# Layer 3's second context: loaded and summed one phase earlier, later sums held behind VectorE's key splits

## Chip, cores, metric

One NeuronCore of a Trainium2 chip runs the whole program. The metric is the device time of one execution in microseconds (us). The core's engines run side by side and meet through semaphores: PE is TensorE (matmuls), PEld its weight loads, DVE is VectorE, ACT is ScalarE, POOL is GpSimd, SP is SyncE (here it only issues DMAs).

## The reference

Four layers of cross attention run one after the other on `x` (8 batches x 100 tokens x 512) with a context `ctx_2048` (8 x 361 x 512). Only the fourth, L3, is touched. Per batch it computes

```python
q = hidden_state @ Wq + bq                 # 32 heads of 16
k = encoder_hidden_state @ Wk + bk         # 8 key heads of 16, each shared by 4 query heads
v = encoder_hidden_state @ Wv + bv
scores = einsum('bkgld,bksd->bkgls', q, k) * scale + encoder_attention_mask
attn = softmax(scores)
out = einsum('bkgls,bksd->bkgld', attn, v) @ Wo + bo
x = layernorm(out + hidden_state) * gamma + beta
```

## The kernel before

Layer 3 has two phases, with a barrier of all engines between them. `layer3_queries` (line 3137 on) transposes the tokens of all batches, projects the queries, and prepares batch 0: its context, keys, values and the first two of four query spreads. `layer3_attention` runs 8 batches x 32 heads, one slot of a loop for each head; the order on every engine is written out by hand and waits are explicit.

The work around the change belongs to `Batch3`. Its buffers for context, keys, values, mask and spread queries are double (batch `b` uses number `b % 2`), but the two halves of a context as they come from memory, `cT_parts` (hi and lo), are single.

- `load_context` (L3054): two DMAs of 722 KB in all, issued by SP, which bring the two halves of batch `b`'s transposed context.
- `sum_context` (L3061): one GpSimd addition of the halves into `cT[b % 2]`, 128 x 1444 elements. It waits for the load; SP waits for it (`cT_summed`) before it overwrites the halves.
- `spread_queries` (L3071): GpSimd, three operations for each of four pairs `m`, which write `q_heads`; the scores of a batch need them (`headed`).
- `project_keys` (L3082) and `project_values` (L3091): TensorE, for batch `b+1` in the slots of batch `b`. The key projection stands at slots 10 to 13 and waits for `cT_summed`; the value projection stands at slots 17 to 26.
- `stack_lo` (L3117): VectorE, four operations a batch at slots 20, 22, 24 and 26. Each subtracts the rounded keys from the keys (both in SBUF, the on-chip memory) and counts up `lo_stacked`.
- `copy_values` (L3126): VectorE at slots 27 and 29, adds a bias (SBUF) to the projected values (PSUM, the matmul result memory).

In every slot TensorE computes `scores` of head h (L3414) and transposes the probabilities of head h-4 (`turned`, L3422); VectorE adds the mask and finds the maximum (`probs`, L3538) and copies odd heads' transposes (`probsT`, L3545), ScalarE takes the exponential (L3476). At some slots TensorE also multiplies probabilities by values (`att`, L3437) and by ones (L3440); the first of these in a batch is at slot 22.

Of the kernel before, what the change touches and what calls it, by code (L numbers as in the profile page):

```python
# [899 lines left out]
def load_features(sp, dst, src, sem):  # L900

    sp.dma_start(dst[:], src.rearrange("(k p) n -> p k n", p=P)).then_inc(sem, 16)
# [2232 lines left out]
def layer3_queries(nc, k, ins, ctx, queries, batch):  # L3135

    with ExitStack() as own:
# [12 lines left out]
        @block.sync  # L3150
        def _(sp):
            load_features(sp, Wq, ins["L3_xattn_Wq"], loaded)
            batch.load_context(sp, k, 0)
            load_features(sp, batch.Wk, ins["L3_xattn_Wk"], batch.loaded)
            load_features(sp, batch.Wv, ins["L3_xattn_Wv"], batch.loaded)
            sp.dma_start(batch.v_bias[:], ins["L3_xattn_bv"].partition_broadcast(P)).then_inc(batch.loaded, 16)
            sp.wait_ge(batch.padded, 1)
            batch.load_mask(sp, ins, 0)
            sp.wait_ge(batch.mask_loaded[0], 16)

        @block.gpsimd
        def _(pool):
            k.sems.clear_ended(pool)
            for s in range(2):
                pool.memset(batch.values[s][:], 0.0)
                pool.memset(batch.cT[s][:, :, S:N3], 0.0)
                pool.memset(batch.keys[s][:, :, N3:EVEN3].bitcast(F32), 0.0)
                last = pool.memset(batch.mask_add[s][:, S:N3], MASKED)
            last.then_inc(batch.padded, 1)
            batch.sum_context(pool, 0)  # L3170
            pool.wait_ge(batch.rows_ready, 1)
            tiles.wait_out(pool, "q", range(Q3))
            for m in range(EARLY3):
                batch.spread_queries(pool, queries, 0, m)
# [77 lines left out]
def layer3_attention(nc, k, ins, ctx, queries, batch, attT, later, out):  # L3252

    BLOCKS = 3
    PAIRS = KV3 // 2
# [29 lines left out]
    with ExitStack() as own:  # L3285
# [8 lines left out]
        mask_add, mask_loaded, headed = batch.mask_add, batch.mask_loaded, batch.headed  # L3294
# [42 lines left out]
        @block.sync  # L3337
        def _(sp):
            for b in range(1, B):
                sp.wait_ge(batch.cT_summed, b)  # L3340
                batch.load_context(sp, k, b)
                if b >= 2:
                    sp.wait_ge(shifted, H3 * (b - 1))
                batch.load_mask(sp, ins, b)
            later.load(sp, ins)
            for b in range(B):
                sp.wait_ge(out_offset, b + 1)
                sp.dma_start(out[b], k.X[:, b, :]).then_inc(stored, 16)
            sp.wait_ge(stored, 16 * B)

        @block.gpsimd
        def _(pool):
            k.sems.clear_ended(pool)
            pool.memset(ones[:, 0, 0:DH3], 1.0)
            pool.memset(ones[:, 0, DH3:R], 0.0)
            pool.memset(ones[:, 1, 0:DH3], 0.0)
            pool.memset(ones[:, 1, DH3:R], 1.0).then_inc(ones_ready, 1)
            for m in range(EARLY3, PAIRS):
                batch.spread_queries(pool, queries, 0, m)
            for b in range(1, B):  # L3360
                if b >= 2:
                    pool.wait_ge(batch.values_done, b - 1)
                pool.wait_ge(headed, BLOCKS * PAIRS * b)
                batch.sum_context(pool, b)
                if b >= 2:
                    pool.wait_ge(scored, H3 * (b - 1))
                for m in range(PAIRS):
                    batch.spread_queries(pool, queries, b, m)
            pool.wait_ge(headed, BLOCKS * PAIRS * B)
            pool.wait_ge(later.loaded, LOADS * 16)  # L3370
            for b in range(B):
                pool.tensor_tensor(k.X[:, b, :], k.X[:, b, :], later.rows["bo"][:], ALU.add).then_inc(residual, 1)
            for b in range(B):
                x, one = k.X[:, b, :], slice(b, b + 1)
                pool.wait_ge(out_variance, b + 1)
                pool.tensor_tensor(stats.inverse[:, one], stats.shifted[:, one], k.minus_half[0:L, 0:1], ALU.pow
                                   ).then_inc(out_powered, 1)
                pool.wait_ge(out_powered, b + 1)
                pool.tensor_scalar(shift[:, one], stats.mean_var[:, b, 0:1], stats.inverse[:, one], -1.0, ALU.mult, ALU.mult
                                   ).then_inc(out_inverted, 1)  # L3380
                if b < LAST:
                    pool.wait_ge(out_normed, b + 1)
                    pool.tensor_tensor(x, x, later.rows["gamma"][:], ALU.mult).then_inc(out_scaled, 1)
                    pool.wait_ge(out_scaled, b + 1)
                else:
                    pool.wait_ge(out_scaled_dve, 1)
                pool.tensor_tensor(x, x, later.rows["beta"][:], ALU.add).then_inc(out_offset, 1)
# [244 lines left out]
```

## Time and profile before

| what | us |
|---|---|
| median of 3 runs | 3355.74 |
| lowest and highest of them | 3352.78, 3358.25 |
| profiled execution, its own time | 3359.38 |
| span that its profile covers | 3357.6 |
| layer 3, query phase, first and last TensorE work | 2963.55 to 3000.02 |
| layer 3, attention, first TensorE work | 3002.84 |

The profile is of one execution; times in its rows count from the start of the span. The profiled execution took 3.64 us more than the median of the three runs. TensorE's clock has two levels, 2.4 GHz (the profile writes 1.00) and 1.2 GHz (0.50), and the profile's rows say which was granted.

### The profile page before, as it was taken

Reading aid. Unit: us, or ns where it says so; the run is one execution under the profiler, and the core shown is the slowest. Engines: PE = TensorE matmul, PEld = TensorE weight load, DVE = VectorE, ACT = ScalarE, POOL = GpSimd, SP = SyncE. Lnnn points to the kernel's source line nnn. Section 1 sums busy time; section 2 is a strip of 40 time slices with the busy share of each in tenths; the row PEclk is TensorE's granted clock in tenths of the full one; section 3 lists DMA queues with packets and bytes.
Section 4 is the critical chain, followed back from the end, with each engine's and each line's share of the span. In section 5 each row is a group of like instructions: output and inputs, shape, how many; then the busy total and the mean of one; then the engine's idle time right before and its main releaser. Section 6 shows DMA issues by size and latency. Waiting matters only on the chain. (4 is left out here: it accounts for less than half of the span.)

```text
span 3357.6 us, 48225 instructions
## 1 busy us (share of the span) xinstructions
PE 3045.8 (91%) x17461; PEld 2572.7 (77%) x17461; DVE 1929.2 (57%) x3925; ACT 1497.4 (45%) x3444; POOL 889.5 (26%) x924
## 2 busy tenths in 40 slices
PE   5999898888879789999999988999999996989997
PEld 4777598574534689989999888998999986965663
DVE  2444542539952666675565766657556555237785
ACT  2444442330111344455544644445544463336773
POOL 0222400326621311141010431104101042036553
PEclk9999999989989899999999999999999998988999
DMA  4231020110010410124110241112411023021110
GB/s 127 66 100 40 26 76 1 49 29 0 0 38 0 123 59 28 47 67 131 41 50 24 80 140 44 43 31 70 130 40 54 20 83 97 7 76 40 40 42 20
DMA packets 131966, 182.78 MB, mean 54 GB/s; under 512 B 17743, under 2 KB 99548, under 8 KB 131740
## 3 DMA queue, kind: packets, MB, share of 16 engines
q1 hardware_dynamic: 119012, 143.96, 14.0%
q0 software_dynamic: 12544, 35.77, 3.4%
q8 instruction: 140, 2.29, 0.3%
q14 instruction: 86, 0.70, 0.1%
q10 hardware_dynamic: 184, 0.05, 0.0%
HBM read 165.88 MB, written 13.86 MB: 54 GB/s over the span
## 5 line engine op out<-in xcount | busy, mean ns | idle before, releaser
L71 PE MATMUL l2a<-l_arena,l_arena 128*128 128x400 f32 (+2 forms) x1856 | 652.2, 351 | 40.3 <-DVE l_arena L2798 13.3
L73 PE MATMUL l2a<-l_arena,l_arena 128*128 128x400 f32 (+2 forms) x1856 | 633.1, 341 | 0.0
L72 PE MATMUL l2a<-l_arena,l_arena 128*128 128x400 f32 (+2 forms) x1856 | 632.5, 341 | 0.0
L71 PEld LDWEIGHTS l2a<-l_arena,l_arena 128*128 128x128 f32 (+1 forms) x1856 | 352.7, 190 | 63.2 <-issue 52.6
L72 PEld LDWEIGHTS l2a<-l_arena,l_arena 128*128 128x128 f32 (+1 forms) x1856 | 354.2, 191 | 2.7
L73 PEld LDWEIGHTS l2a<-l_arena,l_arena 128*128 128x128 f32 (+1 forms) x1856 | 352.4, 190 | 2.0
L2663 ACT ACTIVATE l_arena<-l2a 121x384 fp32r<-121x384 f32 (+1 forms) x208 | 99.6, 479 | 441.8 <-PE l2a L2438 441.8
L2458 PE MATMUL l2a<-l_arena,l_arena 121*128 121x384 f32 (+1 forms) x768 | 279.3, 364 | 3.2 <-DVE l_arena L2864 3.2
L2460 PE MATMUL l2a<-l_arena,l_arena 121*128 121x384 f32 (+1 forms) x768 | 263.9, 344 | 0.0
L2459 PE MATMUL l2a<-l_arena,l_arena 121*128 121x384 f32 (+1 forms) x768 | 263.3, 343 | 0.0
L2313 POOL DMA_DIRECT2D p_dram_layer<-l_arena x128 | 62.7, 495 | 725.2 <-DVE l_arena L2864 723.5
L2842 DVE TENSOR_REDUCE neg_max_layer<-l2a 128x1 f32<-128x362 f32 (+1 forms) x208 | 110.8, 533 | 202.5 <-PE l2a L73 196.2
L3476 ACT ACTIVATE probs<-probs,neg_max 100x363 f32<-100x363 f32 x256 | 151.5, 595 | 100.1 <-DVE neg_max L3538 96.8
L3538 DVE CUSTOM_DVE_ANT_0 probs<-scores,mask 100x363 f32<-100x363 f32 x256 | 133.9, 532 | 84.4 <-PE scores L3414 79.4
L2887 DVE TENSOR_TENSOR l_arena<-Qp_layer,l_arena 128x400 fp32r<-128x400 f32 x256 | 166.7, 712 | 19.6 <-ACT l_arena L2704 19.0
L432 POOL TENSOR_SCALAR probs<-probs,inverse 100x464 f32<-100x464 f32 x128 | 83.6, 653 | 299.2 <-DVE inverse L636 299.0
L2830 DVE TENSOR_TENSOR l_arena<-Qp_layer,l_arena 128x512 fp32r<-128x512 f32 (+1 forms) x208 | 139.1, 670 | 30.0 <-ACT l_arena L2622 30.0
L3422 PEld LDWEIGHTS turned<-ident,probs 100*121 100x121 f32 x768 | 120.6, 197 | 43.6 <-ACT probs L3476 24.1
L2458 PEld LDWEIGHTS l2a<-l_arena,l_arena 121*128 121x128 f32 x768 | 144.5, 188 | 6.0 <-DVE l_arena L2864 3.8
L2864 DVE TENSOR_TENSOR l_arena<-l2a,l_arena 121x384 fp32r<-121x384 f32 (+1 forms) x208 | 112.7, 542 | 62.8 <-ACT l_arena L2663 62.5
L3422 PE MATMUL turned<-ident,probs 100*121 100x100 f32 x768 | 129.6, 280 | 19.2 <-ACT probs L3476 13.0
L2459 PEld LDWEIGHTS l2a<-l_arena,l_arena 121*128 121x128 f32 x768 | 145.0, 189 | 2.2
(443 smaller groups left out, 7015.8 us busy)
## 6 DMA issues: line engine op xcount, KB each, us to landing
l_arena<-in_L_xattn_wq_dram SPq DMA_DIRECT2D x32, 512.0 KB, 3.5
l_arena<-in_L_xattn_wk_dram SPq DMA_DIRECT2D x32, 512.0 KB, 4.5
l_arena<-in_L_xattn_wv_dram SPq DMA_DIRECT2D x32, 512.0 KB, 3.6
l_arena<-in_L_xattn_wo_dram SPq DMA_DIRECT2D x64, 256.0 KB, 2.7
l_arena<-ctxT_hi POOLq DMA_DIRECT2D x16, 724.0 KB, 4.6
l_arena<-ctxT_lo POOLq DMA_DIRECT2D x16, 724.0 KB, 6.0
l0mlp_staged<-in_L_xattn_mlp_w_dram SPq DMA_DIRECT2D x16, 512.0 KB, 4.1
l2mlp_staged<-in_L_xattn_w_fc_dram SPq DMA_DIRECT2D x16, 512.0 KB, 4.5
```

Source lines behind the costliest of these rows:

```text
L71: pe.matmul(out, cut_a(a.hi), cut_b(b.hi), start=start, stop=False)
L72: pe.matmul(out, cut_a(a.hi), cut_b(b.lo), start=False, stop=False)
L73: return pe.matmul(out, cut_a(a.lo), cut_b(b.hi), start=False, stop=stop)
L2458: pe.matmul(out, c_hi[s][0:T2, n, rows], probsT.hi[0:T2, n, ring], start=(n == 0), stop=False)
L2459: pe.matmul(out, c_hi[s][0:T2, n, rows], probsT.lo[0:T2, n, ring], start=False, stop=False)
L2460: mm = pe.matmul(out, c_lo[s][0:T2, n, rows], probsT.hi[0:T2, n, ring], start=False, stop=(n == NT2 - 1))
L2830: dve.tensor_tensor(Qt[i % 2].lo[:, :, 0:n], Qp[:, :, c, rows], Qt[i % 2].hi[:, :, 0:n].bitcast(F32), ALU.subtract).then_inc(qt_lo, 1)
L2864: dve.tensor_tensor(probsT.lo[0:T2, :, cols], ps_t[i % 2][0:T2, 0:NT2 * P].rearrange("p (n l) -> p n l", l=P)[:, :, 0:n], probsT.hi[0:T2, ...
L2887: dve.tensor_tensor(u[h % 2].lo[:, t, :].rearrange("p (b q) -> p b q", q=L), head_columns(Qp, h)[:, t], u[h % 2].hi[:, t, :].bitcast(F32). ...
L3422: mm = pe.transpose(ps_turned[h % 2][0:T3, j * L:(j + 1) * L], probs[h % PROBS][:, j * T3:(j + 1) * T3], k.ident[0:L, 0:L])
L3476: act.activation(probs[h % PROBS][:], probs[h % PROBS][:], ACT.Exp, bias=neg_max[:, h % H3:h % H3 + 1], scale=-1.0).then_inc(exped, 1)
L3538: dve.tensor_tensor_reduce(probs[h % PROBS][:], ps_scores[h % SCORES][0:L, 0:N3], mask_add[b % 2][:], -1.0, 3e38, ALU.add, ALU.min, neg_ma ...
```

## The change

SP issues batch 1's context load in the query phase, once batch 0's sum is done. GpSimd adds it up there too, right behind batch 0's sum. In the attention phase, batch 1's load and sum are gone; for batches 2 to 7 GpSimd's wait for its own spreads (`headed`) now comes first, and a new wait for `lo_stacked` stands ahead of the sum: all four key splits of the batch before must be done.

```diff
@@ layer3_queries, sync
             batch.load_mask(sp, ins, 0)
+            sp.wait_ge(batch.cT_summed, 1)
+            batch.load_context(sp, k, 1)
             sp.wait_ge(batch.mask_loaded[0], 16)
@@ layer3_queries, gpsimd
             batch.sum_context(pool, 0)
             pool.wait_ge(batch.rows_ready, 1)
+            batch.sum_context(pool, 1)
             tiles.wait_out(pool, "q", range(Q3))
@@ layer3_attention, sync
             for b in range(1, B):
-                sp.wait_ge(batch.cT_summed, b)
-                batch.load_context(sp, k, b)
                 if b >= 2:
+                    sp.wait_ge(batch.cT_summed, b)
+                    batch.load_context(sp, k, b)
                     sp.wait_ge(shifted, H3 * (b - 1))
                 batch.load_mask(sp, ins, b)
@@ layer3_attention, gpsimd
             for b in range(1, B):
+                pool.wait_ge(headed, BLOCKS * PAIRS * b)
                 if b >= 2:
                     pool.wait_ge(batch.values_done, b - 1)
-                pool.wait_ge(headed, BLOCKS * PAIRS * b)
-                batch.sum_context(pool, b)
-                if b >= 2:
+                    pool.wait_ge(batch.lo_stacked, PAIRS * b)
+                    batch.sum_context(pool, b)
                     pool.wait_ge(scored, H3 * (b - 1))
                 for m in range(PAIRS):
                     batch.spread_queries(pool, queries, b, m)
```

On SP, at the end of the query phase (the branch L3137 ends it), the two loads of batch 1 stand ahead of the phase's end; before, they opened the attention phase.

```order
 L3057 DMA mask_0<-in_mask_Bx1xSxS_ff_dram 100x361
+L3054 DMA cT_hi<-ctxT_hi 128x4x361
+L3054 DMA cT_lo<-ctxT_lo 128x4x361
 L3137 UNCONDITIONAL_BRANCH
-L3337 UNCONDITIONAL_BRANCH
-L3054 DMA cT_hi<-ctxT_hi 128x4x361
-L3054 DMA cT_lo<-ctxT_lo 128x4x361
```

The load has moved across the barrier, and nothing else on SP has changed its place.

On GpSimd, in the query phase (L3137 is its end): first the rows of before, then those of the changed kernel. `cT_1` is batch 1's context, `q_heads_0` are batch 0's spread queries.

```order
 L3061 TENSOR_TENSOR cT_0<-cT_hi,cT_lo 128x4x361
 L3071 TENSOR_TENSOR q_heads_0<-queries_hi,head_rows 32x800 x2
 L3071 TENSOR_TENSOR q_heads_0<-queries_lo,head_rows 32x800
 L3071 TENSOR_TENSOR q_heads_0<-queries_hi,head_rows 32x800 x2
 L3071 TENSOR_TENSOR q_heads_0<-queries_lo,head_rows 32x800
 L3137 UNCONDITIONAL_BRANCH
```

```order
 L3061 TENSOR_TENSOR cT_0<-cT_hi,cT_lo 128x4x361
 L3061 TENSOR_TENSOR cT_1<-cT_hi,cT_lo 128x4x361
 L3071 TENSOR_TENSOR q_heads_0<-queries_hi,head_rows 32x800 x2
 L3071 TENSOR_TENSOR q_heads_0<-queries_lo,head_rows 32x800
 L3071 TENSOR_TENSOR q_heads_0<-queries_hi,head_rows 32x800 x2
 L3071 TENSOR_TENSOR q_heads_0<-queries_lo,head_rows 32x800
 L3137 UNCONDITIONAL_BRANCH
```

The sum of batch 1 has moved to a place behind batch 0's sum, so the spreads of batch 0's first two pairs queue behind one more load and one more sum; in the attention phase the row between the spreads of batch 0 and those of batch 1 is gone.

On GpSimd, in the attention phase, with waits: from batch 2's last spreads to batch 3's first, as it is for every later batch. Semaphores are shown by the name under which they were first used in the program: `l1c_filled` is `headed`, `l1o_keyed` is `cT_loaded`, `l1o_gated` is `values_done`, `l2ln1_dve_emptied` is `scored`, and `ln2_loaded` is `lo_stacked`.

```order
 L3071 TENSOR_TENSOR q_heads_0<-queries_hi,head_rows 32x800 [waits l1c_filled] x2
 L3071 TENSOR_TENSOR q_heads_0<-queries_lo,head_rows 32x800 [waits l1c_filled]
-L3061 TENSOR_TENSOR cT_1<-cT_hi,cT_lo 128x4x361 [waits l1o_keyed,l1c_filled,l1o_gated]
+L3061 TENSOR_TENSOR cT_1<-cT_hi,cT_lo 128x4x361 [waits ln2_loaded,l1o_keyed,l1o_gated,l1c_filled]
 L3071 TENSOR_TENSOR q_heads_1<-queries_hi,head_rows 32x800 [waits l1c_filled,l2ln1_dve_emptied]
 L3071 TENSOR_TENSOR q_heads_1<-queries_hi,head_rows 32x800 [waits l1c_filled]
```

The sum keeps its place in the queue between the spreads of two batches, and has one more wait.

## Rows read from the trace of the kernel before

**Rows 1.** The page's first line.
```profile
span 3357.6 us, 48225 instructions
```

**Rows 2.** Waits of layer 3: who waited for whom, total us, times, longest.
```profile
PE turned L3422 <- DVE probsT L3545: 4.2, 8, 2.5
PE work L3082 <- POOL cT L3061: 3.9, 1, 3.9
```

**Rows 3.** Chain that ended last, attention phase: start us, us, what.
```profile
3012.42 3.23 POOL cT L3061
...
3018.15 1.26 PE work L3082 x2
...
3021.42 0.64 PE work L3082 x2
...
3030.10 0.81 PE att L3437 x8
...
3035.68 3.60 DVE keys L3117
...
3076.19 0.81 PE att L3437 x8
...
3113.11 0.81 PE att L3437 x8
```

**Rows 4.** PE's instructions in order: start, us, line; idle before and its releaser.
```profile
3002.84 0.98 PE L3414 MATMUL scores<-keys,q_heads 96*100 96x364 f32 x3 [2.83 <-POOL ones L3357]
...
3015.69 1.58 PE L3082 MATMUL work<-cT,Wk 128*128 128x363 f32 x2 [3.93 <-POOL cT L3061]
...
3040.39 0.60 PE L3422 MATMUL turned<-ident,probs 100*121 100x100 f32 x3 [2.49 <-DVE probsT L3545]
```

**Rows 5.** Windows: us, busy time of PE, PEld, DVE, ACT, POOL; clock, DMA share, GB/s.
```profile
2977.50:2990.00 12.50, 12.50 (x44) 7.48 (x44) 1.90 (x3) 3.48 (x7) 4.20 (x3) 1.00 0.00 1
...
3016.00:3020.00 4.00, 4.00 (x12) 2.83 (x12) 1.27 (x4) 0.60 (x1) 3.84 (x3) 0.50 0.75 236
3041.00:3057.50 16.50, 16.50 (x76) 9.97 (x80) 8.90 (x33) 9.53 (x21) 12.88 (x9) 0.50 0.30 98
```

**Rows 6.** POOL's instructions in order, layer 3.
```profile
2973.85 3.23 POOL L3061 TENSOR_TENSOR cT<-cT_hi,cT_lo 128x1444 f32<-128x1444 f32 x1 [7.99 <-DMA cT_lo<-ctxT_lo]
2985.65 3.10 POOL L3071 TENSOR_TENSOR q_heads<-queries_hi,head_rows 32x800 fp32r<-32x800 f32 x2 [8.57 <-DVE queries_lo L3224]
...
2993.78 1.51 POOL L3071 TENSOR_TENSOR q_heads<-queries_lo,head_rows 32x800 fp32r<-32x800 f32 x1
...
3030.26 3.48 POOL L3071 TENSOR_TENSOR q_heads<-queries_hi,head_rows 32x800 fp32r<-32x800 f32 x2
...
3035.64 3.25 POOL L3061 TENSOR_TENSOR cT<-cT_hi,cT_lo 128x1444 f32<-128x1444 f32 x1
...
3063.13 3.25 POOL L3061 TENSOR_TENSOR cT<-cT_hi,cT_lo 128x1444 f32<-128x1444 f32 x1
3086.00 3.10 POOL L3071 TENSOR_TENSOR q_heads<-queries_hi,head_rows 32x800 fp32r<-32x800 f32 x2 [19.61 <-PE scores L3414]
```

**Rows 7.** DVE's instructions in order, layer 3.
```profile
2990.67 1.65 DVE L3117 TENSOR_TENSOR keys<-keysT,keys_hi 32x363 fp32r<-32x363 f32 x1
2992.35 0.88 DVE L3126 TENSOR_TENSOR values<-l3q_work,v_bias 121x64 f32<-121x64 f32 x6
...
3001.35 0.53 DVE L3117 TENSOR_TENSOR keys<-keysT,keys_hi 32x363 fp32r<-32x363 f32 x1
...
3033.31 0.82 DVE L3117 TENSOR_TENSOR keys<-keysT,keys_hi 32x363 fp32r<-32x363 f32 x1
...
3081.77 0.53 DVE L3117 TENSOR_TENSOR keys<-keysT,keys_hi 32x363 fp32r<-32x363 f32 x1
```

**Rows 8.** DMA issues on SP, then loads with KB and median us to landing.
```profile
3002.14 0.53 SPq L3054 DMA_DIRECT2D cT_hi<-ctxT_hi  x1
...
cT_lo<-ctxT_lo SPq DMA_DIRECT2D x5, 722.0 KB, 6.8
```

## Prediction

> **What bounds the kernel now.** The program runs through four layers in sequence, so a change in layer 3 is worth what it saves inside layer 3; the span before is 3357.6 us [rows 1]. I looked first at the waits of layer 3, then at the chain that ended last, then at the instructions of each engine where the chain leaves TensorE. In the waits two entries are of TensorE waiting for work that this change touches: 3.9 us, once, for GpSimd's sum of a context, and, within 4.2 us for VectorE's copies, one wait of 2.5 us [rows 2]. The chain shows both places. At 3012.42 it goes through the sum (3.23 us), with TensorE's key projection behind it at 3015.69 [rows 4]. At 3035.68 it goes through a key split on VectorE that took 3.60 us [rows 3].
>
> *First place.* GpSimd first finishes the spreads of batch 0 and only then adds up batch 1's context, so TensorE, in order, stands at slot 10 for 3.93 us, until 3015.69 [rows 4].
>
> *Second place.* The split at 3035.68 is the same operation that takes 0.53 us elsewhere [rows 3, 7]. GpSimd had begun its sum for batch 2 at 3035.64, 0.04 us earlier, and it ran 3.25 us, to 3038.89 [rows 6]; the split ended at 3039.28, 0.39 us later. The same pattern shows twice on a smaller scale: 1.65 us at 2990.67, and 0.82 us at 3033.31, where the spread that began the pair at 3030.26 ended at 3033.74 and the split at 3034.13 [rows 6, 7], again 0.39 us later. So the split waits until the running GpSimd operation has ended. VectorE's queue stood still for 3.07 us, TensorE for 2.49 us [rows 4], and the clock fell: in the 16.5 us from 3041.0 to 3057.5 TensorE was busy throughout and got 0.50, that is 1.2 GHz [rows 5].
>
> What the second place costs altogether is read from the chain. The first product with the values (slot 22) stands at 3030.10 in batch 0, at 3076.19 in batch 1, and at 3113.11 in batch 2 [rows 3]. The undisturbed period is 36.92 us, the disturbed one 46.09 us: 9.17 us lost.
>
> **The change, part by part.**
>
> *Load in the query phase.* Batch 0's sum ends at 2973.85 + 3.23 = 2977.08 [rows 6]. SP then issues two DMAs of about 0.6 us each; such a load lands 6.8 us after issue [rows 8], so at 2977.1 + 0.6 + 6.8 = 2984.5. From 2977.5 to 2990 the DMA share is 0.00 [rows 5], so it meets nothing. SP has nothing queued behind it but the mask's wait and the barrier.
>
> *Sum in the query phase.* It runs from 2984.5 to 2987.8. The spreads behind it ran from 2985.65 (after a wait for VectorE) to 2993.78 + 1.51 = 2995.29 [rows 6]; they move by 2.1 us, to 2997.4. The phase ends with VectorE's split at 3001.35 + 0.53 = 3001.88 [rows 7]. Cover left: 4.5 us, so the cost is nothing. If the load took more than 11 us instead of 6.8, each microsecond above that would delay the barrier.
>
> *Load and sum leave the attention phase.* SP's load of batch 1 at 3002.14 [rows 8] is replaced by batch 2's, earlier than needed. GpSimd starts batch 1's spreads at 3012.42 instead of 3015.65, and TensorE goes on at slot 10 at once, at 3011.76 instead of 3015.69: 3.93 us less [rows 4]. Against that stands the clock. It was 0.50 there before and after the wait (3016 to 3020 [rows 5]), and a projection step took 1.26 us at 3018.15 and 0.64 us at 3021.42 [rows 3]. If the clock comes back at the same point of the work, nothing is lost; if it comes back at the same time, about two steps more run slowly, 2 x 0.62 = 1.2 us. I take the middle: 3.93 - 0.6 = 3.3 us.
>
> *Next in line at that place:* scores from slot 12 on need batch 0's last spreads, done at 3012.42 as now; TensorE reaches slot 12 about 3 us after 3011.76. No new wait.
>
> *The new wait for `lo_stacked`.* Batch 1's twelve spreads took 3035.64 - 3015.65 = 20.0 us [rows 6], so they now end near 3032.4. The last split, at 3035.68 before, moves by 3.3 us, to 3032.4 as well, so sum 2 starts near 3033 and ends near 3036. Queued behind it are only batch 2's spreads, which wait for batch 0's last scores anyway, and SP's load of batch 3, which stands there too. In later batches the sum moves from 3063.13 to behind the split at 3081.77 + 0.53; it ends near 3085.6, while the spreads behind it begin at 3086.00, after a wait of 19.61 us for the scores [rows 6, 7]. That wait covers it; without it a sum would cost GpSimd 3.25 us, and a batch's spreads (20.0 us) have a period of 36.92 us to finish.
>
> *What is left of the collisions.* The four splits of batch 1 now all fall into the spreads, which are shorter than the sum. A split is held for 0 to 1.12 us there (1.65 - 0.53; 0.29 in the other case) [rows 7]. Of 3.07 us of holding, TensorE felt 2.49, so about 0.58 us is absorbed. Four splits cost between 0 and 4 x (1.12 - 0.58) = 2.2 us; held 0.47 us on the average of 0, 0.29 and 1.12, most cost nothing. I take 0.5 us. So of 9.17 us, 8.7 come back.
>
> **Sum.** 3.3 + 8.7 = 12.0 us. Against the profiled execution's own 3359.4 us that gives 3347.4. The median of the runs is 3.6 us lower than that execution; I do not subtract it again. The second stall hangs on GpSimd's lead of 0.04 us, so some runs will have had less of it, which may be the very difference: 3355.7 less 3.3 and about half of 8.7 gives 3348. I say 3347.
>
> **The rivals.** A change of under 0.2% (6.7 us) can hardly be told from none by a measurement of this kernel; that puts the border at 3349.0.
>
> *Only the first stall was there in most runs.* If VectorE's split usually came first, or the clock usually kept its level over 2.49 us, the second place is worth 0 to 2.5 us. Then 3355.7 - 3.3 = 3352.4, or 3350 with the stall alone. For it: the 0.04 us, and a profiled time above all three runs. Against it: GpSimd's and VectorE's order here both start from the same barrier, so the meeting should recur.
>
> *Spreads instead of the sum.* The splits fall into twelve spreads in a row; if each were held 1.12 us and the delays left TensorE idle long enough for the clock to fall again, 2.2 us and the slow stretch (9.17 - 2.49 = 6.7 us) would return: 3347.4 + 8.9 = 3356, no change. Against it: the splits meet batch 1's spreads in the trace too, ahead of the sum, and the one shown, at 3033.31, lost 0.29 us [rows 7].
>
> *The clock returns earlier.* Without the idle 3.93 us it could be back before the projections: 2.5 steps x 0.62 = 1.6 us more for them and about as much for the heads between, 3344. The trace speaks against it: 16.5 us of unbroken work at 0.50 [rows 5]. The Trainium skill, "TensorE: Matmul & The Clock Gate", section "What's actually happening", says that throttled is the default and activity releases it; by that rule this earlier return would be the likely case, and the trace does not bear it out.
>
> *Slower.* The later sums (six, batches 2 to 7) now run where VectorE adds the values' bias (slots 27 and 29). If those were held as a split is, each batch would stand still for up to 3.07 us, 9.17 with the clock: 6 x 9.17 - 12.0 = 43 us slower, 3402. It decides from 12.0 / 6 = 2.0 us a batch. Against it: six such additions took 0.88 us at 2992.35, amid the spreads, 0.15 us each [rows 7]. The Trainium skill, "SBUF — State Buffer", section "Who interferes with whom", says that a VectorE instruction with two SBUF inputs contends with a GpSimd one that reads SBUF, and one with a single SBUF input outside the two-port modes does not. By that rule the addition, with one input in PSUM, goes free and the key split does not; the trace agrees with both (0.88 us for six, 3.60 us for one).
>
> *The change doesn't do what it says:* a load later than 2989 would carry the stall to the barrier. The empty DMA queues speak against it; no change in time then.
>
> **How the numbers follow.** Both stalls gone: 0.55, with a range of its own of 3343 to 3350. Only the first: 0.22 (3350 to 3354). Spreads hold the splits: 0.08. Earlier clock: 0.08 (3344). Slower: 0.05. Late load: 0.02. The likeliest case gives 3347; from 3342 to 3354 the first, second and fourth lie inside, and what is left out is below 0.2. Faster by over 0.2% holds 0.49 of the first case, 0.05 of the second, and 0.08 of the fourth: 0.62. Slower: 0.05 and a little for the third: 0.06. Same: the rest, 0.32.
>
> **What would show it.** Sum 1 near 2985 and the barrier where it was, relative to layer 3's start. No wait of TensorE for a sum. The first product with values about 23.9 us after the first scores (27.2 before), the next one 37 to 38 us later (46.1 before). No split above 1.65 us, the later sums about 3 us ahead of each batch's spreads, and additions of the values' bias as short as now. I am wrong if the clock is 0.50 for long after slot 26 of batch 0, if the splits of batch 1 are held by about 1 us each, or if the later periods grow beyond 36.92 us.

## The result and the profile after

The changed kernel takes 3348.13 us (median of 20 runs, 3342.18 to 3354.14), the kernel before 3356.61 us in the runs taken beside it (20 runs, 3349.31 to 3370.26). The ratio is 0.9976, 95% interval 0.9968 to 0.9984: faster by 8 us, with 5.4 to 10.7 us inside the interval. The profiled execution took 3346.04 us, with a span of 3344.2 us against 3357.6 [rows 1].

The code below the edits has moved down by three lines: L3414 is now L3417, L3437 is L3440.

Waits of layer 3 after (who waited for whom, total us, times, longest). The wait of TensorE for a sum [rows 2] is gone; GpSimd waits instead, for the key splits and for the two loads of the query phase.

```profile
POOL cT L3061 <- DVE keys L3117: 73.5, 6, 14.9
...
POOL cT L3061 <- DMA cT_lo<-ctxT_lo: 14.7, 2, 7.9
```

GpSimd's instructions after, in order of time.

```profile
2982.65 3.24 POOL L3061 TENSOR_TENSOR cT<-cT_hi,cT_lo 128x1444 f32<-128x1444 f32 x1 [6.76 <-DMA cT_lo<-ctxT_lo]
2985.84 3.10 POOL L3071 TENSOR_TENSOR q_heads<-queries_hi,head_rows 32x800 fp32r<-32x800 f32 x2
...
3030.68 3.28 POOL L3061 TENSOR_TENSOR cT<-cT_hi,cT_lo 128x1444 f32<-128x1444 f32 x1 [0.82 <-DVE keys L3117]
...
3067.55 3.27 POOL L3061 TENSOR_TENSOR cT<-cT_hi,cT_lo 128x1444 f32<-128x1444 f32 x1 [14.47 <-DVE keys L3117]
3071.01 3.10 POOL L3071 TENSOR_TENSOR q_heads<-queries_hi,head_rows 32x800 fp32r<-32x800 f32 x2 [0.19 <-PE scores L3417]
```

Batch 1's sum now stands at 2982.65, and batch 2's is released by a split. Batch 3's (3067.55) ends at 3070.82, 0.19 us before the spreads behind it may start, so it fits as it did not have to before [rows 6].

TensorE's instructions after, in order of time, at the marks of [rows 3, 4].

```profile
3000.47 2.52 PE L3417 MATMUL scores<-keys,q_heads 96*100 96x364 f32 x5 [2.83 <-POOL ones L3360]
...
3009.39 1.46 PE L3082 MATMUL work<-cT,Wk 128*128 128x363 f32 x2
...
3023.39 0.88 PE L3440 MATMUL att<-probsT,values 121*32 121x400 f32 x8
...
3061.14 0.88 PE L3440 MATMUL att<-probsT,values 121*32 121x400 f32 x8
...
3098.06 0.88 PE L3440 MATMUL att<-probsT,values 121*32 121x400 f32 x8
```

The key projection at 3009.39 has no wait. From the first scores to the first product with values it is 22.92 us; before, from 3002.84 [rows 4] to that product's row, it was 27.2 us: 4.3 us less. From there to the next product it is 37.75 us instead of 46.09, 8.3 us less, and then 36.92 us, the undisturbed period. The two products before:

```profile
3030.03 0.88 PE L3437 MATMUL att<-probsT,values 121*32 121x400 f32 x8
...
3076.12 0.88 PE L3437 MATMUL att<-probsT,values 121*32 121x400 f32 x8
```

Windows after (us, busy time of PE, PEld, DVE, ACT, POOL, granted clock, DMA share, GB/s).

```profile
3003.50:3013.00 9.50, 9.38 (x34) 7.50 (x33) 5.62 (x20) 6.06 (x13) 8.96 (x7) 0.50 0.28 97
3014.00:3060.00 46.00, 42.62 (x313) 28.76 (x311) 37.30 (x120) 35.25 (x75) 36.58 (x23) 1.00 0.11 36
```

The clock is low only at the start, and then at 1.00 through the stretch in which it was 0.50 for 16.5 us [rows 5].

VectorE's key splits after: the four of batch 1, then the last of batch 2 with the additions of the values' bias behind it.

```profile
3021.62 1.52 DVE L3117 TENSOR_TENSOR keys<-keysT,keys_hi 32x363 fp32r<-32x363 f32 x1
...
3024.58 0.53 DVE L3117 TENSOR_TENSOR keys<-keysT,keys_hi 32x363 fp32r<-32x363 f32 x1
...
3026.66 1.81 DVE L3117 TENSOR_TENSOR keys<-keysT,keys_hi 32x363 fp32r<-32x363 f32 x1
...
3029.91 0.53 DVE L3117 TENSOR_TENSOR keys<-keysT,keys_hi 32x363 fp32r<-32x363 f32 x1
...
3066.79 0.53 DVE L3117 TENSOR_TENSOR keys<-keysT,keys_hi 32x363 fp32r<-32x363 f32 x1
3068.19 0.48 DVE L3126 TENSOR_TENSOR values<-work,v_bias 121x64 f32<-121x64 f32 x3
3069.89 0.48 DVE L3126 TENSOR_TENSOR values<-work,v_bias 121x64 f32<-121x64 f32 x3
```

Two of batch 1's splits are held, by 0.99 and 1.28 us; none takes 3.60 us. Both triples of bias additions lie inside the sum (3067.55 to 3070.82) and take 0.48 us each; before they took 0.47 to 0.48.

The two profiled executions differ by 13.4 us, more than the runs. The two places of the change give 4.3 + 8.3 = 12.6 us, but 1.6 us of that is lost again behind them, most of it in the last period between such products, 49.75 us instead of 48.74. From the first scores to the end of the span the layer takes 343.8 us instead of 354.7, 11.0 us less. The other 2.4 us come from ahead of the first scores.

### The profile page after: what moved, and what is told of

It is laid out like the page before. It is cut to its first block and busy times, and to the rows that moved or that the text cites. A ratio compares the mean times of both kernels' runs of the same rounds, so it can differ in the third digit from the quotient of the medians.

```text
span 3344.2 us, 48231 instructions
## 1 busy us (share of the span) xinstructions
PE 3037.2 (91%) x17461; PEld 2567.2 (77%) x17461; DVE 1934.0 (58%) x3925; ACT 1497.5 (45%) x3444; POOL 890.9 (27%) x924
## 5 line engine op out<-in xcount | busy, mean ns | idle before, releaser
L2458 PEld LDWEIGHTS l2a<-l_arena,l_arena 121*128 121x128 f32 x768 | 144.5, 188 | 6.0 <-DVE l_arena L2864 3.8
L2459 PEld LDWEIGHTS l2a<-l_arena,l_arena 121*128 121x128 f32 x768 | 145.0, 189 | 2.2
L2460 PEld LDWEIGHTS l2a<-l_arena,l_arena 121*128 121x128 f32 x768 | 144.2, 188 | 2.7
```

What stands on the lines that cost most here:

```text
L2458: pe.matmul(out, c_hi[s][0:T2, n, rows], probsT.hi[0:T2, n, ring], start=(n == 0), stop=False)
L2459: pe.matmul(out, c_hi[s][0:T2, n, rows], probsT.lo[0:T2, n, ring], start=False, stop=False)
L2460: mm = pe.matmul(out, c_lo[s][0:T2, n, rows], probsT.hi[0:T2, n, ring], start=False, stop=(n == NT2 - 1))
```

## Experiments

### The two parts apart

First part alone: the changed kernel without its new wait.

```diff
                     pool.wait_ge(batch.values_done, b - 1)
-                    pool.wait_ge(batch.lo_stacked, PAIRS * b)
                     batch.sum_context(pool, b)
```

> The changed kernel without its new wait for lo_stacked: batch 1's load and sum stay in the query phase, batch 2's sum again follows batch 1's spreads at once. Theory (two separate stalls, the second a meeting that recurs because both engines start from the same barrier): TensorE's wait of 3.9 us for a sum is gone, and batch 2's sum again begins just ahead of a key split, which takes 2 to 3.6 us; first product with values to the next one 45 to 47 us, with the clock at 0.50 for some 10 us or more in between; 3.3 to 4.3 us faster than before, ratio 0.9987 to 0.9990. Rival (the meeting was a chance of 0.04 us in one execution): no split above 1.9 us, 37 to 38 us between the products, and the whole gain of the change, ratio 0.9975.

Measured: 3347.90 us (8 runs), ratio 0.9975 (0.9965 to 0.9986). That is the whole gain of the change, as the rival said. In its profile the fourth split came first, by 0.03 us, and the sum waited for it (3.66 us instead of 3.25). VectorE's row, then GpSimd's:

```profile
3034.33 0.53 DVE L3117 TENSOR_TENSOR keys<-keysT,keys_hi 32x363 fp32r<-32x363 f32 x1
```

```profile
3034.36 3.66 POOL L3061 TENSOR_TENSOR cT<-cT_hi,cT_lo 128x1444 f32<-128x1444 f32 x1
```

The period from product to product was 37.64 us (3028.29 to 3065.93). So my expectation that the meeting must return was wrong: split and sum still stand within hundredths of a microsecond, but in this execution the split came first.

Second part alone: the kernel before, with the new wait.

```diff
                 pool.wait_ge(headed, BLOCKS * PAIRS * b)
+                if b >= 2:
+                    pool.wait_ge(batch.lo_stacked, PAIRS * b)
                 batch.sum_context(pool, b)
```

> The kernel before with only the new wait for lo_stacked ahead of the sums of batches 2 to 7. Theory: TensorE's wait for batch 1's sum stays at 3.9 us, no split above 1.9 us, 37 to 38 us from the first product with values to the next, no fall of the clock there; 4 to 9 us faster than before, ratio 0.9973 to 0.9988. Rival (the second stall is seldom there, the gain is the first stall's): ratio 0.9993 to 1.0003.

Measured: 3351.01 us (11 runs), ratio 0.9986 (0.9976 to 0.9996), 4.7 us faster, inside the theory's bounds. TensorE's rows show the first stall unchanged and the period of 37.78 us:

```profile
3016.42 1.58 PE L3082 MATMUL work<-cT,Wk 128*128 128x363 f32 x2 [3.94 <-POOL cT L3061]
...
3030.88 0.88 PE L3439 MATMUL att<-probsT,values 121*32 121x400 f32 x8
...
3068.66 0.88 PE L3439 MATMUL att<-probsT,values 121*32 121x400 f32 x8
```

Batch 1's first split took 1.83 us and, against the expectation, a short fall of the clock lies in the period (3062.2 to 3065.6). The second place is a loss of its own, then. In the runs it was worth some 5 us, though 8.3 us in the profiles.

### What holds the split

The sum of each context in four pieces, all else as before.

```diff
-        pool.tensor_tensor(self.cT[b % 2][:, :, 0:S], self.cT_parts[0][:], self.cT_parts[1][:], ALU.add
-                           ).then_inc(self.cT_summed, 1)
+        for t in range(KT):
+            last = pool.tensor_tensor(self.cT[b % 2][:, t, 0:S], self.cT_parts[0][:, t, :], self.cT_parts[1][:, t, :],
+                                      ALU.add)
+        last.then_inc(self.cT_summed, 1)
```

> The kernel before with each context's sum made of four GpSimd additions of 128 x 361 instead of one of 128 x 1444, all else as it was. Theory (a key split waits until the one running GpSimd operation has ended): the split that met the sum takes at most 1.3 us instead of 3.60, TensorE's stall behind it is under 1 us and the clock stays at 1.00, 37 to 38.5 us between the products; the wait for batch 1's sum grows by 0.2 to 0.5 us; 3 to 8 us faster, ratio 0.9976 to 0.9991. Rival (the two engines share the memory's bandwidth, so the split is slow as long as any part of the sum runs): the split still takes about 3 us or more, and the time is that of before.

Measured: 3354.92 us (11 runs), ratio 0.9989 (0.9977 to 1.0001), too near to no change to tell. The profile decides. The sum again began 0.04 us ahead of the fourth split (GpSimd's row, then VectorE's):

```profile
3035.22 3.99 POOL L3062 TENSOR_TENSOR cT<-cT_hi,cT_lo 128x361 f32<-128x361 f32 x4
```

```profile
3035.26 1.31 DVE L3119 TENSOR_TENSOR keys<-keysT,keys_hi 32x363 fp32r<-32x363 f32 x1
```

The split took 1.31 us, not 3.60, though the whole sum ran to 3039.21: it waited for one piece, and the next piece waited for it (1.25 us instead of 0.95). So the rival, a split that is slow as long as any part of the sum runs, is ruled out. The Trainium skill, "SBUF — State Buffer", section "SBUF: two separate sides", says the same: whichever of the two operations starts first has the shared ports for the whole instruction. The clock stayed, and the period was 37.64 us (3029.61 to 3067.25). The wait for batch 1's sum grew to 4.36 us, as expected, because the four pieces together take 3.65 us where one operation took 3.22. The 8.4 us of that period are not all seen at the end: from the first scores to the end of the span it is 351.1 us, against 354.7 in the profile before.

The hold made on purpose: the changed kernel with its wait one short, so that from batch 3 on each sum begins between the third and the fourth split.

```diff
-                    pool.wait_ge(batch.lo_stacked, PAIRS * b)
+                    pool.wait_ge(batch.lo_stacked, PAIRS * b - 1)
```

> The changed kernel with the new wait one short: the sums of batches 2 to 7 wait for three of the four key splits, so that from batch 3 on a sum begins just ahead of the fourth split on purpose. Theory (a split waits for the end of the running GpSimd operation, and most of it reaches TensorE): from batch 3's sum on, five fourth splits take 1.8 to 2.5 us instead of 0.53 (the split stands about 1.9 us behind the one before it, the sum runs 3.27 us and so about 1.4 us longer); after 0.58 us of cover each such batch is 0.8 to 1.4 us longer, 4 to 7 us in all if the clock stays, and up to 6.7 us more for each fall of the clock as long as the one of before; ratio to before 0.998 to 1.003, that is 4 us or more slower than the changed kernel. Rival (holds of that size are covered): periods stay at 36.9 to 37.4 us and the ratio at 0.9975.

Measured: 3356.94 us (12 runs), ratio 1.000 (0.9985 to 1.0015): the whole gain is lost again. GpSimd's row, then VectorE's third and fourth split of batch 2:

```profile
3070.80 3.25 POOL L3061 TENSOR_TENSOR cT<-cT_hi,cT_lo 128x1444 f32<-128x1444 f32 x1 [12.09 <-DVE keys L3117]
```

```profile
3070.04 0.53 DVE L3117 TENSOR_TENSOR keys<-keysT,keys_hi 32x363 fp32r<-32x363 f32 x1
3072.41 2.04 DVE L3117 TENSOR_TENSOR keys<-keysT,keys_hi 32x363 fp32r<-32x363 f32 x1
```

The sum ends at 3074.05, the split at 3074.45, 0.40 us later, as at the three places of before. Five fourth splits took 2.03 to 2.05 us, so they were held by 1.5 us, and the five periods are 38.37 to 38.87 us against 36.92: about 1.5 us each, and 1.95 in the one that has a short fall of the clock in it as well. So at the fourth split nothing of the hold was covered, and with no long fall of the clock the price is that of the hold. Five times 1.5 us is 7.5 us; by the two ratios (1.000 against 0.9976) the runs lost some 8 us, with an uncertainty of several.

### What is left in the first period

Batch 1's last two pairs of spreads wait for the splits.

```diff
                 for m in range(PAIRS):
+                    if b == 1 and m == 2:
+                        pool.wait_ge(batch.lo_stacked, PAIRS * 2)
                     batch.spread_queries(pool, queries, b, m)
```

> The changed kernel, and of batch 1's spreads the last two pairs also wait until the four splits of batch 1 are done. Theory (what is left of 0.83 us in the first period is splits held by spreads): splits of batch 1 at slots 22, 24 and 26 take 0.53 us, the period from product to product is 36.9 to 37.3 us instead of 37.75, no new wait for the spreads; 0.4 to 0.9 us faster than the changed kernel, ratio to before 0.9972 to 0.9977. Rival (the later spreads or the later sum of batch 2 stop TensorE): a wait for scores or for the sum of 1 to 5 us in batch 1, ratio 0.998 or above.

Measured: 3349.99 us (11 runs), ratio 0.9977 (0.9968 to 0.9986). All four splits took 0.53 us and no new wait of TensorE appeared. The first period was 37.34 us instead of 37.75, a little above what was expected. It has a short fall of the clock in it (3056.8 to 3060.3), which the changed kernel has not there; the next two periods with such a fall take 37.28 and 37.37 us (more below). So of the 0.83 us that the changed kernel loses, 0.4 us is shown to be the holds, and the fall may hide the rest; the runs can't tell. From the first scores to the end of the span it is 343.8 us, as in the changed kernel.

The same, and the output bias's eight GpSimd additions, ahead of which the last batch's splits now come:

```diff
             pool.wait_ge(headed, BLOCKS * PAIRS * B)
+            pool.wait_ge(batch.lo_stacked, PAIRS * B)
             pool.wait_ge(later.loaded, LOADS * 16)
```

> The kernel with batch 1's last two pairs of spreads behind the splits, and in addition the eight GpSimd additions of the output bias behind the last batch's splits (they held two of these for 1.65 and 1.32 us). Theory: all splits of the last batch take 0.53 us, its period is 0.5 to 1.5 us shorter, and the time is 1 to 2 us below that of the changed kernel, which the measurement can hardly tell; ratio to before 0.9968 to 0.9977. Rival (VectorE's holds in the last batch are covered by TensorE's work, or the bias additions now come late for the sums of the output): no change of the period, ratio 0.9976 or above.

Measured: 3349.69 us (9 runs), ratio 0.9971 (0.9955 to 0.9987). The splits of batches 1 and 7 all took 0.53 us, and the time is not to be told from the changed kernel's. The last period was 48.22 us instead of 49.75, as much shorter as the theory has it; but the first part alone, whose last splits were held (0.91 and 1.32 us), also had 48.22. Both have the clock low for one stretch of 3.4 us in that period and the changed kernel for two, so it is not shown that the holds made the difference. From the first scores to the end of the span it is 345.0 us, against 343.8 in the changed kernel. It isn't shown to be better, and the experiments give no version that is.

### How often the stalls meet

The kernel before, unchanged, in four further profiles: the first on one chip, the other three on another.

> The kernel before, unchanged, one more profile, for how often the second stall is there. Theory (the meeting recurs): a split of 3 us or more at batch 1, TensorE idle for 2 us or more behind it, 45 to 47 us between the products. Rival (a chance of hundredths of a microsecond): all splits below 1.9 us, 37 to 38 us between the products.

> The kernel before, unchanged, a further profile to see how often the second stall comes with its fall of the clock. Theory (it recurs in every execution, the gain in the runs is smaller for another reason): a split of batch 1 of 3 us or more and 46 us between the products. Rival (it is there in about half of the executions): in some of the three further profiles 37 to 40 us between the products.

> As the look ahead of it: 46 us between the products by the theory that the stall recurs always, 37 to 40 us in some of the three by the rival.

> As the two looks ahead of it: 46 us between the products by the theory that the stall recurs always, 37 to 40 us in some of the three by the rival.

Measured: with the profile ahead of the prediction there are five of the kernel before.

| profile | time, us | longest split of batch 1, us | product to product, us | first scores to the end, us |
|---|---|---|---|---|
| ahead of the prediction | 3359.38 | 3.60 | 46.09 | 354.7 |
| first further one | 3361.51 | 3.12 | 46.08 | 358.1 |
| second | 3364.35 | 3.60 | 46.09 | 357.9 |
| third | 3349.85 | 1.13 | 37.06 | 347.2 |
| fourth | 3360.39 | 3.12 | 46.07 | 358.0 |

Four have the second stall and one has not. The third further one, VectorE's third and fourth split, then GpSimd's sum, then TensorE's two products:

```profile
3030.84 1.13 DVE L3117 TENSOR_TENSOR keys<-keysT,keys_hi 32x363 fp32r<-32x363 f32 x1
3033.41 0.53 DVE L3117 TENSOR_TENSOR keys<-keysT,keys_hi 32x363 fp32r<-32x363 f32 x1
```

```profile
3033.49 3.59 POOL L3061 TENSOR_TENSOR cT<-cT_hi,cT_lo 128x1444 f32<-128x1444 f32 x1
```

```profile
3027.56 0.88 PE L3437 MATMUL att<-probsT,values 121*32 121x400 f32 x8
...
3064.62 0.88 PE L3437 MATMUL att<-probsT,values 121*32 121x400 f32 x8
```

The split was 0.08 us ahead, and the period was 37.06 us. There is nothing between: 46.07 to 46.09, or 37.06, some 9 us apart, with one chip showing both. So "in every execution" is refuted, as the rival had it: the second stall is a matter of order and is missing in part of the executions. That part being one half isn't shown; here it is one in five. The execution without the second stall shows about what the first is worth by itself: 347.2 us from the first scores to the end, against 343.8 in the changed kernel, 3.4 us less.

The first part alone, a second profile:

> The changed kernel without the new wait, one more profile, for whether the wait is needed. Theory (with the first part alone split and sum meet within 0.05 us, and either can be first): 37 to 38 us between the products if the split is first, as in the profile at hand, 40 to 47 us if the sum is. Rival (the split is always first there): 37 to 38 us again, with the split ahead of the sum by 0.02 us or more.

Measured: the split at 3025.79, the sum at 3025.82, again 0.03 us behind it; period 37.10 us. In both profiles of this kernel the new wait would have changed nothing at that place. Whether the order can turn there as well isn't settled by two.

## Why the prediction was right

**First stall: 3.3 us said, 4.3 us measured.** The wait of 3.93 us went, and no other took its place. I had taken off 0.6 us for a clock that comes back later in the work. It came back at 3013.35, 4 us behind the start of the projections, where before it was 4.6 us (3020.24), so nothing was to be taken off. In the five profiles of the kernel before, the stretch from the first scores to the first product took 26.7 to 27.3 us, so the gain is 3.8 to 4.4 us, depending on the execution.

**Query phase: free, as said.** The load landed sooner than forecast: the sum began at 2982.65, 6.7 us after SP's first issue at 2975.92, where 0.6 + 6.8 = 7.4 us was said. (Each of the two DMAs carries 722 KB [rows 8]; that is not the sum of both, as the section on the kernel before has it.) The spreads ended at 2995.66, and the phase's last split still stood at its end (2998.97). The first scores came 38.05 us after the layer's first matmul, before 39.29; the low clock in that phase lasted from 2969.0 to 2972.4 instead of to 2975.9. The change has no part in that: the fall began before batch 1's load was issued, and the third further profile of the unchanged kernel has the short one too (38.06 us).

**Second stall: 8.7 us said, 8.3 us in the profiles.** The mechanism is as predicted: the split waits for the end of the one running GpSimd operation (four pieces: 1.31 us; on purpose: 2.04 us, with the end 0.39 to 0.40 us behind GpSimd's each time). The term for the splits held by spreads was mis-sized: 0.5 us said, 0.83 us measured, with two holds of 0.99 and 1.28 us where I had most of them cost nothing. One split took 1.81 us, so the sign "no split above 1.65 us" failed, and holds of about 1 us, which I had named as a sign of being wrong, did come. I had let 0.58 us of each hold be absorbed. That is near what the third split shows. Four profiles have no fall of the clock in the first period and a hold of that split: the changed kernel, the one with the wait one short, the second of the first part alone, and the unchanged kernel that lacks the second stall. There it was held by 1.28, 1.04, 0.64 and 0.60 us, and the period is longer than 36.92 us by 0.83, 0.60, 0.19 and 0.14: about 0.45 us less each time. The first split was held too (by 0.32 to 0.99 us), and in these four nothing of that is left over to be seen. At the fourth split, as the five holds made on purpose show, none of 1.5 us was absorbed.

**The sum and the runs.** 12.0 us was worked out for one execution and 12.6 us came at the two places (11.0 us over the whole attention phase), but the runs moved by 8 us. I had kept back the profiled execution's 3.6 us over the median because the meeting hung on 0.04 us. That doubt was right: an execution without it took 3349.85 us, against 3359 to 3364 with it, and the wait alone gained 4.7 us in the runs. What share of the timed runs has the stall I can't say. With 4 in 5, as in the profiles, 4.3 + 0.8 x 8.3 = 10.9 us would be gained, just outside the interval; half would give 8.5. So that 3347 lay within 1.2 us of the measured median is in part luck: the full 12.0 us off the median would have been 3343.7, and what put the number right was to start from one execution 3.6 us above it, with a share of one half that no run had shown. Much of the spread from run to run lies ahead of the change: the first scores stand anywhere from 2996.4 to 3006.1 us in the thirteen profiles.

**The rivals.** "Only the first stall was there in most runs" was too strong as I put it, but its mechanism holds for a part of them. What I had set against it, that both engines start from the same barrier and so the meeting should recur, failed: in one of five executions of the unchanged kernel the split came first. The earlier clock did not come (0.50 to 3013). The slower case is refuted by the bias additions, 0.48 us a triple inside the sum. The new wait gains 4.7 us by itself, but on top of the first part the measurements show nothing for it: the first part alone gives the same 0.9975, and in both its profiles the split came first. Whether moving 3 us of work out of GpSimd's queue turned the order, or these are two executions in which it happened to fall so, isn't shown. The wait makes that order certain.

## What to carry to other kernels

A GpSimd operation of 3 us with SBUF inputs can stop VectorE for its whole length, so put long ones where VectorE has no operation with two SBUF inputs, or cut them in pieces: a hold is then one piece long (1.31 us instead of 3.60), though the sum in four pieces grew by 0.4 us and the runs don't show a gain from it. Where two engines arrive within hundredths of a microsecond, one profile shows one order only; profile the kernel several times before the stall is priced into the runs. A stall of 2.5 us that lowers TensorE's clock may cost 9 us: read the price from period to period, not from the wait.

## What was not expected

The clock also falls without a long wait. In the last kernel of "What is left in the first period" (batch 1's spreads and the bias additions behind the splits), each of the six periods between the products was 37.47 to 37.50 us, not 36.92, and in each the clock fell once for about 3.5 us. Windows around the first three falls (columns as above):

```profile
3055.00:3065.00 10.00, 8.82 (x55) 7.06 (x53) 9.24 (x29) 7.68 (x17) 9.52 (x7) 0.83 0.00 1
3092.50:3102.50 10.00, 8.82 (x55) 7.07 (x53) 9.19 (x30) 8.01 (x17) 0.64 (x1) 0.83 0.00 0
3130.00:3140.00 10.00, 8.82 (x55) 7.06 (x53) 9.14 (x30) 8.02 (x17) 0.63 (x1) 0.83 0.01 2
```

The longest idle time of TensorE in the 9 us ahead of the first of them (3058.4 to 3061.8) is 0.64 us. The changed kernel has the same one at the same place and keeps its clock there; its row stands second:

```profile
3056.07 0.53 PE L3428 MATMUL turned<-ident,probs 100*121 100x100 f32 x3 [0.64 <-ACT probs L3482]
```

```profile
3053.54 0.53 PE L3425 MATMUL turned<-ident,probs 100*121 100x100 f32 x3 [0.64 <-ACT probs L3479]
```

The three are alike to hundredths, 37.5 us apart, with a mean clock of 0.83: the fall recurs at the same place of every batch. It costs 0.3 to 0.6 us where it comes. The changed kernel has it in one of its periods (37.32 us), the first part alone in several in one profile and in one in the other, and the kernel before in one to three; so it is no matter of the change. Why it sets in, and in which executions, stays open. It adds up to some 3 us to an execution, as much as the differences that were asked for here.
